# Turning a new group's tokens on VectorE and through DRAM instead of on TensorE, in a gated attention kernel

### What is the reference?

```python
x = L0_attn_x                                   # 8 x 512 x 512 float32
xn = layernorm(x)
q, k, v = (einsum('bpd,hde->bphe', xn, W) + b for W, b in ((W_Q, b_Q), (W_K, b_K), (W_V, b_V)))   # 16 heads of 128
attn = softmax(causal(einsum('bqhe,bkhe->bhqk', q, k) / sqrt(128)))
s = einsum('bqhe,hed->bqd', einsum('bkhe,bhqk->bqhe', v, attn), W_O) + b_O
g = silu(fp8_quant_dequant(xn) @ fp8_quant_dequant(weight).T + bias)
out = x + s * g
```

### What does the change do?

For groups 1 to 3, VectorE normalises two tiles at a time and turns their 32x32 blocks into `xres` (`stage_x`). This happens in unit k = 3 of four pairs before the change (in the first group in k = 3 of two pairs and k = 1 and 3 of a third). SyncE stores `xres` to DRAM and reads it back with the blocks in place (`turn_x`). ScalarE and VectorE split hi and lo from there at the change (`split_staged_x`, `rest_staged_x`), and `front` is gone from `pair`. As `xres` is in use until then, GpSimd's `finish` waits for the new group's `xT_lo`: six tiles come ahead of `rest_wo` in the new group's first pair, and two between `rest_wv` and `rest_wqk`. In the head, x is loaded tile by tile and normalised as one batch; in the tail, some products and sums change place, and GpSimd takes two of the last four sums.

```diff
+            def turn_x(group, b, half):
+                count = (group - 1) * 4 + b * 2 + half
+                sp.wait_ge(x_staged, count + 1)
+                sp.wait_ge(x_back, 16 * QB * count)
+                sp.dma_start(x_staged_rows, xres[:].rearrange("p s d -> p (s d)")).then_inc(x_stored, 16)
+                sp.wait_ge(x_stored, 16 * count + 16)
+                for q in range(QB):
+                    rows = x_staged_rows.rearrange("(a k) (b c) -> k a b c", a=QB, b=QB)[:, :, q, :]
+                    tiles = xn[q * B:(q + 1) * B, b * TT + 2 * half:b * TT + 2 * half + 2, :]
+                    sp.dma_start(tiles.rearrange("p s d -> p (s d)"), rows).then_inc(x_back, 16)
...
@@ tensor, pair
-                    if next_group is not None and h == 1:
-                        base = next_group * GT + b * TT
-                        pe.wait_ge(acc_done, n * 8 + 2 * k - 2)
-                        for t in range(2):
-                            front(b, t, base + t + 1)
...
-                    if next_group is not None and h == 1:
-                        for t in range(2, TT):
-                            front(b, t, base + t + 1)
...
@@ tensor, tail
-            for t in (2, 3, 0, 1):
-                if t < 2:
-                    pe.wait_ge(acc_done, n * 8 - 5 + t)
+            for t in (2, 3):
                 project_last_out(t, 0)
             weigh_v(4 * n - 1, 1, 1, (n - 1) * 4 + 4)
+            for t in range(2):
+                pe.wait_ge(acc_done, n * 8 - 5 + t)
+                project_last_out(t, 0)
...
@@ gpsimd, pair
+                if group is not None and not last:
+                    pool.wait_ge(xT_lo_done, (group + 1) * GT + TT)
                 if done_group is not None:
-                    finish(done_group, range(TT, TT + 2))
+                    pool.wait_ge(xT_lo_done, (done_group + 2) * GT)
+                    finish(done_group, range(0, GT - 2))
                 rest_wo(n)
                 if not last:
                     rest_wv(n + 1)
                 if done_group is not None:
-                    finish(done_group, range(TT + 2, GT - 1))
+                    finish(done_group, range(GT - 2, GT))
                 if not last:
                     rest_wqk(0, n + 1)
+                if last:
+                    finish_kept(group, range(0, TT))
+                else:
+                    rest_wqk(1, n + 1)
                 if done_group is not None:
-                    finish(done_group, range(GT - 1, GT))
                     for stored in out_stored:
                         pool.wait_ge(stored, done_group * (GT * 8) + GT * 8)
-                if last:
-                    finish_kept(group, range(0, TT))
-                elif group is not None:
-                    finish(group, range(0, 2))
-                if not last:
-                    rest_wqk(1, n + 1)
-                if group is not None and not last:
-                    finish(group, range(2, TT))
...
@@ vector
+            def stage_x(group, b, half):
+                if group > 1:
+                    for stored in out_stored:
+                        dve.wait_ge(stored, (group - 1) * (GT * 8))
+                dve.wait_ge(x_loaded[b], group * 16 + b * 16)
+                dve.wait_ge(x_stored, ((group - 1) * 4 + b * 2 + half) * 16)
+                at = b * TT + 2 * half
+                for t in range(at, at + 2):
+                    normalise(t, group * GT + t)
+                for i in range(2):
+                    dve.wait_ge(xn_ready, group * GT + at + i + 1)
+                    ins = nc.vector.transpose(x_staging[:, :, i, :, :].rearrange("p q k c -> p k q c"),
+                                              xn[:, at + i, :].rearrange("p (k q c) -> p k q c", q=QB, c=B))
+                ins.then_inc(x_staged, 1)
+
+            def rest_staged_x(group, b, tiles):
+                done = group * GT + b * TT + (tiles[0] + 2) % TT
+                for i, t in enumerate(tiles):
+                    dve.wait_ge(xT_hi_done, done + i + 1)
+                    hi, lo = (x[:, :, b * SEQ + t * P:b * SEQ + (t + 1) * P].rearrange("p k (a c) -> p a k c", a=QB)
+                              for x in (xT_hi, xT_lo))
+                    nc.vector.tensor_tensor(lo, staged_x(b, t), hi.bitcast(F32), ALU.subtract).then_inc(xT_lo_done, 1)
...
@@ vector, pair
+                    if isinstance(n, int) and n % HP == 0 and n > 0 and k == 0:
+                        rest_staged_x(n // HP, 1, (0, 1))
...
+                    stage_part("before k")
...
@@ vector, tail
             for t in range(TT):
                 dve.wait_ge(o_made, PAIRS * 8 - 3 + t)
                 nc.vector.tensor_tensor(acc[:, TT + t, :], last_o_ps[t][:], gate[:, TT + t, :], ALU.mult).then_inc(acc_done, 1)
+            for t in range(2, TT):
                 dve.wait_ge(acc_done, PAIRS * 8 - 3 + t)
-                nc.vector.tensor_tensor(xn[:, TT + t, :], xn[:, TT + t, :], acc[:, TT + t, :], ALU.add).then_inc(last_sum, 1)
+                nc.vector.tensor_tensor(xn[:, TT + t, :], xn[:, TT + t, :], acc[:, TT + t, :], ALU.add).then_inc(last_sums, 1)
```

More of the change, by code:

```diff
@@ L79, in attention_gated_ffn @@
     ffn_rows = ffn_w.rearrange("(t p) d -> p t d", p=P)
+    x_staged_rows = nc.dram_tensor("x_staged_rows", [P, 2 * D], F32).ap()
     turned_rows = nc.dram_tensor("turned_rows", [P, QB * PT_BLOCKS * B], F32).ap()
@@ L149, in attention_gated_ffn, with staged_x @@
         last_o_ps = [*o_ps, q_ps, k_ps]
+        x_staging = xres[:].rearrange("p s d -> p (s d)").rearrange("p (q t k c) -> p q t k c", q=QB, t=2, k=KT)
+        def staged_x(b, t):
+            half = xn[:, b * TT + t // 2 * 2:b * TT + t // 2 * 2 + 2, :].rearrange("p s d -> p (s d)")
+            return half.rearrange("p (a t k c) -> p t a k c", a=QB, t=2, k=KT)[:, t % 2]
         z_blocks = z_ps[:].rearrange("p (i a c) -> p a i c", a=QB, c=B)
@@ L154, in attention_gated_ffn @@
         x_loaded = [sem(f"x_loaded{b}") for b in range(GB)]
+        first_loaded = [sem(f"first_loaded{t}") for t in range(TT)]
+        x_staged, x_stored, x_back = sem("x_staged"), sem("x_stored"), sem("x_back")
         stats_loaded = [sem(f"stats_loaded{slot}") for slot in range(2)]
-        first_half_loaded, bias_loaded = sem("first_half_loaded"), sem("bias_loaded")
+        bias_loaded = sem("bias_loaded")
         bcast_loaded, ffn_loaded = sem("bcast_loaded"), sem("ffn_loaded")
@@ L166, in attention_gated_ffn @@
         ffn_quant, ffn_turned, ffn_w_ready = sem("ffn_quant"), sem("ffn_turned"), sem("ffn_w_ready")
-        last_sum, last_stored = sem("last_sum"), sem("last_stored")
+        first_sums, last_sums, last_stored = sem("first_sums"), sem("last_sums"), sem("last_stored")
         dve_step, waited_apart = sem("dve_step"), sem("waited_apart")
@@ L193, in over_pairs @@
                 pair(n, early=True)
-            with eng.Fori(FFN_PAIR + 1, HP - 1) as n:
-                pair(n, twice=True)
+            for n in range(FFN_PAIR + 1, HP - 1):
+                pair(n, twice=True, stage=stage_of(n))
             for group in range(GROUPS - 1):
@@ L200, in over_pairs @@
                 pair(start + 1)
-                with eng.Fori(start + 2, start + HP - 1) as n:
-                    pair(n)
+                if group == GROUPS - 2:
+                    with eng.Fori(start + 2, start + HP - 1) as n:
+                        pair(n)
+                else:
+                    pair(start + 2)
+                    for n in range(start + 3, start + HP - 1):
+                        pair(n, stage=stage_of(n))
             pair(PAIRS - 1, last=True)
@@ L225, in group_count, with stage_of, staged_half @@
             return (n >> 3) * GT
+        def stage_of(n):
+            m = n % HP
+            if n < HP:
+                halves = {4: {3: 0}, 5: {3: 1}, 6: {1: 2, 3: 3}}
+            else:
+                halves = {3: {3: 0}, 4: {3: 1}, 5: {3: 2}, 6: {3: 3}}
+            return (n // HP + 1, halves[m]) if m in halves else None
+        def staged_half(stage, k, place, twice):
+            if stage is None or place != "before k" or k not in stage[1]:
+                return None
+            return stage[0], stage[1][k] // 2, stage[1][k] % 2
         def ffn_tile(n, k, early, twice, last):
@@ L233, in ffn_tile, with n_is_change @@
             return n if k == (1 if last else 3) else None
+        def n_is_change(n):
+            return isinstance(n, int) and n % HP == HP - 1
         def quantise_steps(n, k, place, early, twice, last):
-            if early or twice or last:
+            if twice:
+                at = {(0, "after z"): (1, range(0, 4)), (0, "after v"): (1, range(4, 6)), (2, "after z"): (3, range(0, 6))}
+                if (k, place) not in at:
+                    return None
+                unit, steps = at[k, place]
+                return ffn_tile(n, unit, early, twice, last), steps
+            if early or last:
                 tile = ffn_tile(n, k + 1, early, twice, last)
```

(147 more changed lines are left out.)

5 lines of the change are left out of this document (2 added, 3 removed).

### Where does the old version spend its time?

The page is one execution under the profiler, slowest core; times in us unless marked ns, Lnnn a source line. Parts: engine busy times, 40 slices in busy tenths (PEclk is TensorE's granted clock), DMA queues, the critical chain, the costliest instruction groups (busy, mean ns, idle before and its releaser), DMA issues.

```text
span 1974.4 us, 34607 instructions
## 1 busy us (share of the span) xinstructions
PE 1950.1 (99%) x10824; PEld 1696.9 (86%) x10824; DVE 1448.7 (73%) x3398; ACT 1286.2 (65%) x2976; POOL 420.3 (21%) x245
## 2 busy tenths in 40 slices
PE   8999999999999999999999999999999999999997
PEld 7888888888888888888888888888888888888886
DVE  6888877777776767766877667677687776676776
ACT  4777756666666666666666666666666666666664
POOL 1111112211531111122251121111235112211113
PEclk9999999999999999999999999999999999999999
DMA  6655354443754344444465543444447444434432
GB/s 187 179 138 164 102 179 136 111 113 102 237 163 123 106 120 126 122 135 121 118 213 153 136 123 101 122 128 122 136 125 214 129 137 134 124 101 120 130 102 96
DMA packets 215214, 267.86 MB, mean 136 GB/s; under 512 B 14496, under 2 KB 177872, under 8 KB 215120
## 3 DMA queue, kind: packets, MB, share of 16 engines
q1 hardware_dynamic: 210960, 253.05, 45.2%
q0 software_dynamic: 4160, 13.63, 2.1%
HBM read 175.01 MB, written 91.62 MB: 135 GB/s over the span
## 4 chain that ended last, share of the span: by engine, by line
PE 95%; DVE 3%; ACT 1%; issue 1%; DMA 1%; SPq 0%; DVEq 0%; POOL 0%; ACTq 0%
PE q_ps L351 12%; PE q_ps L353 12%; PE q_ps L352 12%; PE o_ps L353 6%; PE o_ps L351 6%; PE k_ps L351 6%; PE k_ps L352 6%; PE k_ps L353 6%; PE o_ps L352 6%; PE z_ps L351 4%; PE z_ps L353 3%; PE z_ps L352 3%; PE scores_ps L351 3%; PE scores_ps L352 3%; PE scores_ps L353 3%; PE k_ps L428 1%
## 5 line engine op out<-in xcount | busy, mean ns | idle before, releaser
L655 ACT ACTIVATE probs<-probs,least 128x128 f32<-128x128 f32 (+3 forms) x512 | 283.5, 556 | 244.5 <-DVE least L1105 242.5
L351 PE MATMUL q_ps<-wv_hi,xT_hi 128*128 128x256 f32 x1016 | 297.7, 293 | 1.0 <-DVE q_lo L889 1.0
L353 PE MATMUL q_ps<-wv_hi,xT_lo 128*128 128x256 f32 x1016 | 287.5, 283 | 0.0
L352 PE MATMUL q_ps<-wv_lo,xT_hi 128*128 128x256 f32 x1016 | 287.3, 283 | 0.0
L732 POOL TENSOR_TENSOR wo_lo<-raw_qk,wo_hi 128x1024 fp32r<-128x1024 f32 x32 | 76.8, 2401 | 932.2 <-ACT wo_hi L574 905.9
L732 POOL TENSOR_TENSOR wqk_lo<-raw_qk,wqk_hi 128x1024 fp32r<-128x1024 f32 x64 | 161.9, 2529 | 505.6 <-ACT wqk_hi L566 495.2
L1064 DVE TENSOR_TENSOR pT_lo<-turned,pT_hi 128x512 fp32r<-128x512 f32 x254 | 189.5, 778 | 80.9 <-ACT pT_hi L637 80.8
L671 ACT ACTIVATE probs<-probs,rowinv 128x128 f32<-128x128 f32 (+3 forms) x512 | 245.9, 560 | 0.7 <-DVE rowinv L1115 0.7
L1084 DVE STREAM_TRANSPOSE turned<-probs 128x128 f32<-128x128 f32 x762 | 236.2, 370 | 0.0
L1105 DVE CUSTOM_DVE_ANT_0 probs<-scores_ps,mask 128x128 f32<-128x128 f32 (+3 forms) x512 | 224.0, 487 | 6.7
L351 PE MATMUL q_ps<-xT_hi,wqk_hi 128*128 128x512 f32 x512 | 206.6, 404 | 0.3 <-DVE v_lo L895 0.3
(11 more groups left out here) (153 smaller groups left out, 4508.7 us busy)
## 6 DMA issues: line engine op xcount, KB each, us to landing
turned_rows<-turned SPq DMA_DIRECT2D x127, 640.0 KB, 3.0
turned<-turned_rows SPq DMA_DIRECT2D x508, 160.0 KB, 3.4
raw_qk<-in_L_attn_W_Q_dram SPq DMA_DIRECT2D x64, 256.0 KB, 3.9
raw_qk<-in_L_attn_W_K_dram SPq DMA_DIRECT2D x64, 256.0 KB, 4.3
raw_v<-in_L_attn_W_V_dram SPq DMA_DIRECT2D x32, 512.0 KB, 5.1
raw_qk<-in_L_attn_W_O_dram SPq DMA_DIRECT2D x32, 512.0 KB, 4.8
xn<-in_L_attn_x_dram SPq DMA_DIRECT2D x9, 1024.0 KB, 9.4
gate<-in_L_attn_x_dram SPq DMA_DIRECT2D x6, 1024.0 KB, 8.4
```

The source lines that it names most:

```text
L351: nc.tensor.matmul(ps, left_hi, right_hi, start=first, stop=False, skip_group_check=True)
L352: nc.tensor.matmul(ps, left_hi, right_lo, start=False, stop=False, skip_group_check=True)
L353: return nc.tensor.matmul(ps, left_lo, right_hi, start=False, stop=last, skip_group_check=True)
L655: e = nc.scalar.activation(probs[:, cols], probs[:, cols], ACT.Exp, bias=least[:, i:i + 1], scale=-1.0, accum_out=rowsum[:, i:i + 1])
```

### How fast was the old version?

| what | us |
|---|---|
| median of the runs | 1980.14 |
| the profiled execution, its span | 1977.02, 1974.4 |
| TensorE busy | 1950.1 (99% of the span), granted clock 0.998 |
| VectorE busy | 1448.7 (73%) |
| ScalarE busy | 1286.2 (65%) |
| GpSimd busy | 420.3 (21%) |
| TensorE waiting, longest: z_ps for pT_lo | 5.2 in 3 waits |
| o_ps of `front` for xT_lo, in the head | 3.6 in 1 wait |
| o_ps for z_lo, in the tail | 1.5 in 1 wait |
| last sums in the tail, VectorE xn L1195 | 0.69 each, four of them |

### What did the forecast say?

The prediction took TensorE, busy for 99% of the span, to bound the kernel. 1980 - 15 (work and waits removed) + 30 (stalls at three changes) + 2 (turns and splits) = 1997 us, range 1983 to 2011 for 8 times in 10.

### Faster or slower?

Change in run time: +1.9%.

The changed kernel takes 2017.99 us (median of five runs, 2015.82 to 2019.76) against 1980.14 us before (1977.59 to 1982.3): the ratio is 1.0189, with a 95% interval of 1.0175 to 1.0203. It is slower, and by more than was forecast: +37.9 us instead of +17.

A forecast was written before the change was run, and what follows sets the result against it.

The forecast's parts named there:

- the main mechanism: First pair after each group change: GpSimd's finishing tiles delay wv_lo and wqk_lo, stalling TensorE about 30 us over three changes.
- the length of GpSimd's chain: New group's first pair: GpSimd starts near 519.5, wv_lo ends near 557.7, wqk_lo near 571.3; stalls about 8.6 us per change.
- the chosen tile: GpSimd's finishing tile from 549.35 to 554.92 us in the kernel before: 5.57 us, taken for each tile, six making 33.4.
- 10 us of transposes: TensorE: eight transposes hold the next product back 0.8 us; twelve such eights go, gaining 10 us.
- 5 us in head and tail: Head's 3.6 us wait in part, tail's 1.5 us z_lo wait and two 0.69 us VectorE sums: 5 us gained.
- The loss of 2 us that was allowed for the splits: VectorE's extra turns and ScalarE's splits ahead of k_hi: may add some 2 us in all.

### Why was the prediction wrong?

**The direction and the main mechanism held.** The forecast was slower, because GpSimd would finish six tiles of the old group ahead of the weights' lo parts wo_lo and wv_lo, and two more ahead of wqk_lo, while TensorE waits for these parts. That is the main cause of the 37.9 us: the lo parts come 56.4 us too late over the three changes, and the gains make up for only a part of it. The order is shown to be the cause from both sides. With only three tiles left ahead of wo_lo and wv_lo, and the other five moved behind them, the changed kernel takes 1959.57 us instead of 2017.99 us. With only the changed kernel's order of GpSimd's work put into the kernel before, that one takes 2029.11 us against 1977.94 us.

**The term that failed is the length of GpSimd's chain.** It was put at 8.6 us of stall per change of group, up to 12 where loads are slow, and 30 us in all. From the start of the new group's first pair to the end of wqk_lo the sum had 55.7 us; the trace has 66.4 us (505.84 to 572.24). TensorE would have wanted it at 47.0 us (515.63 to 562.66 in the kernel before). So GpSimd is 19.4 us late at the first change, and by the same reckoning 19.0 and 18.0 us at the others: 56.4 us. The 10.7 us between 55.7 and 66.4 are almost all finishing tiles: six took 41.5 us (510.53 to 552.02) instead of 33.4, two took 13.3 us (556.60 to 569.89) instead of 11.1.

**One of the shortest tiles stood for all eight.** The 5.57 us of the chosen tile held a wait of 1.20 us for its load of x. A tile 30 us earlier in the same timeline of the kernel before, from 519.12 to 527.93 us, took 8.81 us, with a wait of 4.45 us:

```profile
519.12 0.55 POOL L769 DMA_DIRECT2D xres<-in_L_attn_x_dram  x1
...
525.45 1.30 POOL L775 TENSOR_TENSOR xres<-xres,acc 128x512 f32<-128x512 f32 x1 [4.45 <-DMA xres<-in_L_attn_x_dram]
527.34 0.59 POOL L777 DMA_DIRECT2D out_dram<-xres  x1 [0.60 <-POOL xres L775]
...
552.43 1.30 POOL L775 TENSOR_TENSOR xres<-xres,acc 128x512 f32<-128x512 f32 x1 [1.20 <-DMA xres<-in_L_attn_x_dram]
```

From the issue of the load to the end of the store's issue, the 24 tiles of the kernel before took 5.53 to 9.21 us, 6.78 us on the mean. With that mean the sum would have come to 18.3 us of stall per change (8.6 + 8 x 1.21), near the 18.8 us measured (56.4 us over three changes), and to about 2022 us. Eight tiles in series multiply the error of one.

**The tiles did not become slower.** In the changed kernel the 24 tiles took 6.77 us on the mean. The sum of the waits for loads of x did grow, from 46.4 to 56.8 us, but in the kernel before six tiles waited for VectorE's acc as well, 10.6 us in all, and their loads ran on meanwhile:

```profile
POOL xres L775 <- DMA xres<-in_L_attn_x_dram: 46.4, 24, 4.9
...
POOL acc L772 <- DVE acc L1046: 10.6, 6, 2.0
```

From a load's issue to the sum that waits for it there are 4.26 us on the mean before and 4.25 us after. In both kernels one tile per change waits 4.45 to 4.86 us for its load. It is the first tile whose load was issued after SyncE issued the loads of the next group's 2 MB of x (at the first change 519.12 after 516.17 us in the kernel before, 510.53 after 510.24 us in the changed one). That these transfers slow it was read from the order of the issues only, and not tried. The Trainium skill (DMA: Bandwidth & Descriptors, Rules for kernel authors) says to issue a transfer early and wait for it late. GpSimd issues each load only 1.3 us of work ahead of its wait, and the 2.37 us that each tile of the changed kernel then waits agree with the rule.

**A term was left out: the clock after the waits.** TensorE's granted clock is 1.00 before the new group's first pair and falls in its waits. From 572 to 576 us, behind a wait of 5.62 us, it is 0.50, the level of 1.2 GHz (the stretch, its length, busy time of each engine, then granted clock):

```profile
500.00:505.84 5.84, 5.84 (x41) 5.48 (x40) 3.85 (x7) 3.53 (x7) 2.30 (x1) 1.00 0.68 203
572.00:576.00 4.00, 3.70 (x9) 2.93 (x10) 0.00 (x0) 0.00 (x0) 0.24 (x1) 0.50 0.00 0
```

The Trainium skill (TensorE: Matmul & The Clock Gate, What's actually happening) says that idleness lowers the clock to half. The stretch at 0.50 agrees. The stretches behind the last wait of each pair took 45.28 us in the changed kernel and 39.25 us with dummy transposes in the waits, so the clock costs 6.0 us over the three changes. The whole kernel took 2013.54 us with these transposes, 4.5 us less, but the kernel before was 2.2 us faster beside it too.

**The gain was larger than forecast.** 15 us were expected: 10 us of transposes and 5 us in head and tail. The trace shows 20.5 us: 10.5 us in the pairs that lost the transposes, 3.8 us in the head, 3.7 us in the tail, and 2.5 us in the first group's pairs. Of the latter, 1.1 us are three waits of TensorE for xq, in pairs that quantise two tiles, which are gone. VectorE's added turns ahead of the change cost nothing that shows: no unit with them is longer by over 0.15 us. The loss of 2 us that was allowed for the splits is about the right size: with the lo parts in time, the first three units behind each change are still longer, by 2.3 us in all, and the first two units are not longer where the order alone was changed. That the splits make this loss was not tried apart.

The account closes: 56.4 us of late lo parts and 6.0 us of clock, less 20.5 us, make 41.9 us; the profiled spans differ by 41.8 us.

### What carries over to other kernels?

When side work on an engine that is mostly idle is moved, follow that engine's own order up to the next thing that the busy engine wants from it: GpSimd was busy for 21% of the span and still set the pace for 60 us at each change. Put what others wait for ahead of what nobody waits for: moving five of eight tiles behind wo_lo and wv_lo was worth 58 us here (56 us when each kernel is compared with the kernel before beside it). And where several pieces of work run one after another, take the mean of the whole piece from the profile, not the cleanest row, and multiply by their number. The mean of one kind of wait misleads where another wait hides part of it.

### What did the runs show of the hardware?

- In this kernel the lower clock cost time only behind the last wait of a stretch. The changed kernel's mean clock of 0.987 over 2016.2 us looks like an estimated 26 us lost (0.013 x 2016.2), but the rows give 6.0 us. The rest of the slow time is idle, or ahead of another wait that would have ended no sooner.
- Waits for loads are harmless where nothing hangs on them: with five of the eight tiles moved behind wo_lo and wv_lo the 24 waits for loads of x were as long (57.2 us against 56.8 us), and the kernel was 58 us faster.
